# Pair interactions: other sizes and order of the first loads, sums in quarters, and another order of the last y parts

**Profiler page.** How to read it: one execution, slowest core, us unless ns; L and a number is a source line. 1 busy time by engine, 2 the same in 40 slices (tenths; PEclk the granted TensorE clock), 3 DMA queues, 4 the chain that set the end, 5 groups by cost and what they waited for, 6 DMA issues and landing times.

```text
span 598.8 us, 26146 instructions
## 1 busy us (share of the span) xinstructions
PE 579.0 (97%) x10320; PEld 269.5 (45%) x10320; DVE 566.3 (95%) x496; ACT 505.9 (84%) x4121; POOL 358.8 (60%) x82
## 2 busy tenths in 40 slices
PE   4999999999999999989999999998999999999996
PEld 1334345345544546434454554533555454533452
DVE  3999999999999999999999999999999999999991
ACT  0399999999089999999639999999926999999981
POOL 1664737764976473673787365666487746376630
PEclk9899999999999999999999999999999999999999
DMA  8995051407301325033800403321650050600000
GB/s 341 420 412 190 3 190 62 138 24 284 126 20 38 143 74 195 3 143 124 281 23 20 153 29 118 149 92 54 217 208 3 21 178 3 230 3 3 3 3 36
DMA packets 13515, 71.24 MB, mean 119 GB/s; under 512 B 1872, under 2 KB 1872, under 8 KB 10832
## 3 DMA queue, kind: packets, MB, share of 16 engines
q1 hardware_dynamic: 10512, 58.99, 27.2%
q10 hardware_dynamic: 2880, 10.58, 4.4%
HBM read 67.47 MB, written 2.10 MB: 116 GB/s over the span
## 4 chain that ended last, share of the span: by engine, by line
PE 96%; DMA 2%; issue 1%; ACTq 0%; ACT 0%
PE terms L514 72%; PE sums L550 18%; PE y_ps L606 4%; DMA k_sb<-in_k 2%; PE terms L616 1%; PE terms L529 1%; PE y_ps L616 0%; ACT seconds L799 0%; ACTq L771 0%; ACT pair_sums L745 0%; ACT pair_sums L751 0%; ACTq L770 0%; ACTq L769 0%; ACTq L719 0%
## 5 line engine op out<-in xcount | busy, mean ns | idle before, releaser
L738 ACT ACTIVATE batch_products<-batch_products 128x64 f32<-128x64 f32 x2048 | 489.5, 241 | 16.7 <-DVE batch_products L679 14.1
L712 POOL TENSOR_TENSOR firsts<-firsts,seconds 128x2048 f32<-128x2048 f32 x78 | 358.6, 4599 | 220.9 <-DVE seconds L679 220.9
L514 PE MATMUL terms<-x_sb,k_sb 64*32 64x512 f32 x5888 | 448.8, 597 | 10.1 <-DMA k_sb<-in_k 8.7
L738 ACT ACTIVATION_READ_ACCUMULATOR batch_products<-batch_products 128x1 f32 x2048 | 384.5, 188 | 0.0
L514 PEld LDWEIGHTS terms<-x_sb,k_sb 64*32 64x32 f32 x5888 | 153.8, 106 | 191.7 <-issue 87.6
L550 PE MATMUL sums<-firsts,sel_sb 64*32 64x512 f32 (+1 forms) x1456 | 215.1, 593 | 5.0 <-issue 4.8
L679 DVE TENSOR_TENSOR firsts<-terms,quad_x 128x1024 f32<-128x1024 f32 x160 | 194.7, 1217 | 13.0 <-PE terms L514 12.6
L679 DVE TENSOR_TENSOR seconds<-terms,quad_x 128x1024 f32<-128x1024 f32 x160 | 194.6, 1216 | 1.4 <-PE terms L514 0.7
L514 PE MATMUL terms<-k_sb,x_sb 64*32 64x512 f32 x2048 | 176.6, 591 | 0.0
L679 DVE TENSOR_TENSOR batch_products<-terms,batch_x 128x1024 f32<-128x1024 f32 x128 | 155.7, 1217 | 4.8 <-PE terms L514 4.2
L514 PEld LDWEIGHTS terms<-k_sb,x_sb 64*32 64x32 f32 x2048 | 56.4, 106 | 59.2 <-issue 28.7
(11 more groups left out here) (12 smaller groups left out, 17.3 us busy)
## 6 DMA issues: line engine op xcount, KB each, us to landing
inner_x<-in_x_in SPq DMA_DIRECT2D x12, 2048.0 KB, 8.6
x_sb<-in_x SPq DMA_DIRECT2D x32, 512.0 KB, 4.5
quad_x<-in_x_quads SPq DMA_DIRECT2D x24, 512.0 KB, 5.3
batch_x<-in_x_batch SPq DMA_DIRECT2D x4, 1024.0 KB, 7.2
k_sb<-in_k ACTq DMA_DIRECT2D x2, 1536.0 KB, 35.9
k_sb<-in_k ACTq DMA_DIRECT2D x2, 1024.0 KB, 27.6
k_sb<-in_k ACTq DMA_DIRECT2D x2, 768.0 KB, 16.7
out_y<-y_sb ACTq DMA_DIRECT2D x6, 256.0 KB, 4.4
```

The costliest lines, as they stand in the source:

```text
L514: mm = pe.matmul(terms[n % TERM_RING][32 * q:32 * q + 32, h, :], fixed, moving, start=True, stop=True, tile_position=(64 * h, 32 * q), ski ...
L712: nc.gpsimd.tensor_tensor(first, first, second, ALU.add).then_inc(folds_ready, 1)
L738: done = nc.scalar.activation(pair, pair, ACT.Copy, accum_out=batch_sums[:, i, at:at + 1])
```

**Starting point.**

- time, median of 3 runs: 600.66 us (599.82 to 601.2)
- profiled execution, time / span: 600.78 / 598.8 us
- PE, matmuls: 579.0 us busy (97%)
- DVE: 566.3 us busy (95%), 496 instructions
- ScalarE (ACT): 505.9 us busy (84%)
- GpSimd (POOL): 358.8 us busy (60%)
- DVE multiplication, 128x1024: 1217 ns
- POOL fold, 128x2048: 4599 ns
- ScalarE short sum, 128x64: 241 ns, 2048 of them

**Reference program.**

```python
rows, cols = np.triu_indices(32, k=1)
p = feat_emb[:, rows, :]
q = feat_emb[:, cols, :]
pij = jnp.einsum('bpe,dpe,bpd->bp', p, kernel, q)
y = pij @ W.T + b
```

**Modification.** The loads of the kernel's columns get other sizes, and three of them are issued before `sel`, while `ident` and `bias` go to the end, each constant with a semaphore of its own. ScalarE's 16 short sums of a batch unit are issued in four parts of 4 (behind the unit by 1, 2, 2 and 3 places) instead of two of 8 (behind by 1 and 3). The first sum of a new bank is planned 6 places behind the end of the last one instead of 4. In the last tile, the second to last group is folded by POOL too; four y parts, not two, are laid beside units; banks 0 and 1 of output 0 are saved with the bias ahead of the end, the PSUM bank is then used by output 1, and DVE adds the rest of output 0.

```diff
-KERNEL_LOADS = [1, 2, 3, 2, 3, 4, 4, 6, 6]
+KERNEL_LOADS = [1, 1, 2, 2, 3, 4, 4, 6, 8]
-LAG = {"quad": 8, "in": 4, "bank": 4}
+LAG = {"quad": 8, "in": 4, "bank": 6}
-LAST_UNFOLDED = (P - 2, P - 1)
+LAST_UNFOLDED = P - 1
-LAST_Y = {107: 0, 113: 1}
+LAST_Y = {74: (0, 0), 102: (0, 1), 108: (1, 0), 119: (1, 1)}
+LAST_Y_SAVED = max(at for at, (o, _) in LAST_Y.items() if o == 0) + 2
...
-        last_y = (y_ps[:, :], terms[(N * TILES - 3) % TERM_RING][:, 0, :])
+        last_y = (terms[(N * TILES - 3) % TERM_RING][:, 0, :], y_ps[:, :])
...
-            sp.wait_ge(y_saved, 2 * TILES - 1)
+            sp.wait_ge(last_y_added, 1)
             sp.dma_start(out[0, TILES - 1], last_y_sb[0]).then_inc(y_stored, 16)
...
-            def sum_group(t, g):
+            def sum_round(t, g, c):
 
                 nonlocal rounds
                 if folded(t, g):
                     wait_fold(pe, t, g)
+                elif c == 0:
+                    pe.wait_ge(products_ready, products_by(False, t, POS[g, GROUP - 2]))
                 else:
                     wait_products(pe, t, g)
                 pe.wait_ge(rounds_summed, rounds)
                 wait_bank(t, g)
-                for c in range(1 if folded(t, g) else 2):
-                    sum_rows(t, g, c, slice(0, 128), 0, True).then_inc(rounds_summed, 1)
-                    rounds += 1
+                sum_rows(t, g, c, slice(0, 128), 0, True).then_inc(rounds_summed, 1)
+                rounds += 1
...
             remaining = [g for g in SUM_ORDER if tail(last, g)]
-            known = [k for k in Y_PARTS[1] if k != SUM_BANKS - 1]
             for g in remaining[:-2]:
-                sum_group(last, g)
-            pe.wait_ge(products_ready, products_by(False, last, N - 3))
+                sum_round(last, g, 0)
+            sum_round(last, P - 1, 0)
+            sum_round(last, remaining[-2], 0)
+            sum_round(last, P - 1, 1)
             pe.wait_ge(turned_saved, TILES)
-            for k in known:
-                y_part(1, k, k == known[0])
             pe.wait_ge(y_parts_done, parts)
-            for k in known:
-                if k not in LAST_Y.values():
-                    y_part(0, k, False)
-            for g in remaining[-2:]:
-                sum_group(last, g)
+            y_part(1, BANKS - 1, False)
+            y_part(0, BANKS - 1, True)
             pe.wait_ge(sums_saved, SUM_BANKS * TILES)
-            for o in range(2):
+            for o in (1, 0):
                 y_part(o, SUM_BANKS - 1, False).then_inc(last_y_ready, 1)
...
+            dve.wait_ge(y_saved, 2 * TILES - 1)
+            dve.wait_ge(last_y_ready, 2)
+            nc.vector.tensor_tensor(last_y_sb[0], last_y[0], last_y_sb[0], ALU.add).then_inc(last_y_added, 1)
...
-                for e in range(8):
-                    pair = home(t, g, i)[:, part, EMB * e:EMB * e + EMB]
-                    at = 16 * (g - P) + 8 * part + e
+                for e in range(4 * part, 4 * part + 4):
+                    pair = home(t, g, i)[:, e // 8, EMB * (e % 8):EMB * (e % 8) + EMB]
+                    at = 16 * (g - P) + e
                     done = nc.scalar.activation(pair, pair, ACT.Copy, accum_out=batch_sums[:, i, at:at + 1])
-                if part == 1:
+                if part == 3:
                     done.then_inc(batch_units_summed, 1)
...
-            load_k(0)
-            act.dma_start(sel_sb[:], sel).then_inc(consts_landed, 16)
-            act.dma_start(bias_sb[:], bias).then_inc(consts_landed, 16)
-            act.dma_start(ident_sb[:], ident).then_inc(consts_landed, 16)
-            for a in range(1, len(KERNEL_LOADS)):
+            for a in range(3):
+                load_k(a)
+            act.dma_start(sel_sb[:], sel).then_inc(sel_landed, 16)
+            for a in range(3, len(KERNEL_LOADS)):
                 load_k(a)
             act.dma_start(wt_sb[:], wt).then_inc(w_landed, 16)
-            act.wait_ge(consts_landed, 48)
+            act.dma_start(ident_sb[:], ident).then_inc(ident_landed, 16)
+            act.dma_start(bias_sb[:], bias).then_inc(bias_landed, 16)
...
-                    for part in range(2):
-                        if at - 1 - 2 * part >= 0 and ORDER[at - 1 - 2 * part] in BATCH_UNITS:
-                            m = BATCH_UNITS.index(ORDER[at - 1 - 2 * part])
+                    if t == TILES - 1 and at == LAST_Y_SAVED:
+                        save_y(t, 0)
+                    for part, behind in enumerate((1, 2, 2, 3)):
+                        if at >= behind and ORDER[at - behind] in BATCH_UNITS:
+                            m = BATCH_UNITS.index(ORDER[at - behind])
                             if m not in SUMMED_BY_POOL:
                                 sum_batch_unit(t, m, part)
             save_sums(TILES - 1, SUM_BANKS - 1)
-            act.wait_ge(y_stored, 32 * (TILES - 1))
             wait_fold(act, TILES - 1, P - 3)
-            for o in range(2):
-                act.wait_ge(last_y_ready, o + 1)
-                nc.scalar.activation(last_y_sb[o], last_y[o], ACT.Identity, bias=bias_sb[:, o:o + 1]).then_inc(y_saved, 1)
+            act.wait_ge(last_y_ready, 1)
+            nc.scalar.activation(last_y_sb[1], last_y[1], ACT.Identity, bias=bias_sb[:, 1:]).then_inc(y_saved, 1)
```

More of the change, by code:

```diff
@@ L160, in folded @@
 def folded(t, g):
-    return GROUPS[g][0] == "quad" and not (t == TILES - 1 and g in LAST_UNFOLDED)
+    return GROUPS[g][0] == "quad" and not (t == TILES - 1 and g == LAST_UNFOLDED)
 def by_pool(g, i):
@@ L321, in bass_pair_interactions @@
         y_ps = ctx.enter_context(nc.psum_tensor("y_ps", [128, COLS], F32))
-        last_y = (y_ps[:, :], terms[(N * TILES - 3) % TERM_RING][:, 0, :])
+        last_y = (terms[(N * TILES - 3) % TERM_RING][:, 0, :], y_ps[:, :])
         last_y_sb = (y_sb[:, :], seconds[:, (P * TILES - 3) % SECOND_RING, 0, :COLS])
-        consts_landed = sem("consts_landed")
+        sel_landed = sem("sel_landed")
+        ident_landed = sem("ident_landed")
+        bias_landed = sem("bias_landed")
         w_landed = sem("w_landed")
@@ L348, in bass_pair_interactions @@
         last_y_ready = sem("last_y_ready")
+        last_y_added = sem("last_y_added")
         y_stored = sem("y_stored")
@@ L523, in half_turn @@
                     wait_slot(n)
+                    if t == 0:
+                        pe.wait_ge(ident_landed, 16)
                     pe.wait_ge(batch_units_summed, units_summed(False, len(BATCH_UNITS) * (t + 1) - 1))
@@ L624, in beside @@
                 if t == TILES - 1 and at in LAST_Y:
-                    of, item = t, ("y", 0, LAST_Y[at])
+                    of, item = t, ("y", *LAST_Y[at])
                 elif of == TILES - 1 and item[0] == "y":
@@ L641, in _ @@
                     if (t, at) == (0, min(SLOTS)):
-                        pe.wait_ge(consts_landed, 48)
+                        pe.wait_ge(sel_landed, 16)
                     begun = beside(t, at)
@@ L762, in save_y @@
                     act.wait_ge(y_stored, 16 * (2 * t + o))
-                act.wait_ge(y_parts_done, BANKS * (2 * t + o + 1))
+                act.wait_ge(y_parts_done, BANKS * 2 * t + (BANKS * (o + 1) if t < TILES - 1 else BANKS - 2))
+                if 2 * t + o == 0:
+                    act.wait_ge(bias_landed, 16)
                 nc.scalar.activation(y_sb[:, :], y_ps[:, :], ACT.Identity, bias=bias_sb[:, o:o + 1]).then_inc(y_saved, 1)
-                act.wait_ge(y_saved, 2 * t + o + 1)
-                act.dma_start(out[o, t], y_sb[:, :]).then_inc(y_stored, 16)
-            load_k(0)
-            act.dma_start(sel_sb[:], sel).then_inc(consts_landed, 16)
-            act.dma_start(bias_sb[:], bias).then_inc(consts_landed, 16)
-            act.dma_start(ident_sb[:], ident).then_inc(consts_landed, 16)
-            for a in range(1, len(KERNEL_LOADS)):
+                if t < TILES - 1:
+                    act.wait_ge(y_saved, 2 * t + o + 1)
+                    act.dma_start(out[o, t], y_sb[:, :]).then_inc(y_stored, 16)
+            for a in range(3):
+                load_k(a)
+            act.dma_start(sel_sb[:], sel).then_inc(sel_landed, 16)
+            for a in range(3, len(KERNEL_LOADS)):
                 load_k(a)
             act.dma_start(wt_sb[:], wt).then_inc(w_landed, 16)
-            act.wait_ge(consts_landed, 48)
+            act.dma_start(ident_sb[:], ident).then_inc(ident_landed, 16)
+            act.dma_start(bias_sb[:], bias).then_inc(bias_landed, 16)
             for t in range(TILES):
```

**After the run.** Run time went down by 1.6%.

The changed kernel takes 590.87 us (590.50 to 591.39, 4 runs), the kernel before 600.79 us on the same chip; the ratio is 0.9838 with a 95% interval of 0.9821 to 0.9855, so 9.9 us are gone.

What follows compares the result with a forecast made beforehand. DVE's 496 multiplications were taken to set the pace, with PE behind it; 600.7 less 3.0 (start), 1.0 (middle) and 3.9 (end), plus 0.5 (loop), gave 593.3 us; predicted 593.2, range 591.2 to 596.2.

Steps and rivals of the forecast that it cites:

- the start: Before DVE is in step: the second load, halved and issued 1.7 us earlier, arrives about when PE needs it; 3.0 us saved, lastingly.
- the middle: Around 268 us, where DVE idles 1.34 us for a bank's save: quarters and the bank's lag of 6 save 1.0 us.
- the end: Behind the last product: fewer y parts and rounds, two waits covered, less 0.2 us for POOL's fold; 3.9 us saved.
- The forecast's 0.66: PE's granted clock in the kernel before, two products after the load wait, where DVE idles another 0.48 us.
- 0.5 for the loop: Last tile's loop: two y parts move in, 1.7 us of PE time mostly fitting its slack; 0.5 us lost.
- the 0.2 us set aside for it: At the end: POOL's added fold should end near 585.7 us, just as PE reaches that round; 0.2 us lost.
- the round that left: Behind the last product: one of four rounds of sums leaves, saving 0.9 us.
- two y parts: Behind the last product: two y parts, 0.86 us each, leave the end, saving 1.7 us.
- its two waits: Behind the turn: PE's waits for the copy (0.77 us) and the last save (0.70) get covered, saving 1.4 us.
- The other side: Second load still after 13 us, clock dips, bank rounds and y parts crowd PE: about 601 us; no separate chance given.

**Why the prediction was right in direction and short in size.**

**The main cause.** The 9.9 us come from three places: the start, one sum in the middle of each tile, and the end. At the start PE no longer waits for the second load of the kernel's columns. At the end two products with W move into the loop, one round of sums goes, and two waits are covered by other work. In the middle, in each tile (an order of 124 units and a turn), PE came to the first sum over rows of the last of three banks, and had to wait until ScalarE had saved the bank before. The greater lag moves this sum from place 99 to place 100 of the order (with two others, which show no wait). With the old lag put back alone the kernel took 593.7 us in place of 590.9; with that move alone in the kernel before it took 597.3 in place of 601.0. With the old loads put back it took 593.1, with the new loads alone 598.0 in place of 601.0. With the old end put back it took 594.3. The end (3.4 us, by putting it back), the lag (3.7) and the loads (3.0, both by making them alone in the kernel before) add up to 10.1 us, the whole of the gain within the spread of the runs. Issuing ScalarE's 16 short sums in four parts (quarters) and not two (halves) is worth nothing that the times show: with the halves put back the kernel took 590.96 us. The traces show two differences that cancel there: in the last tile DVE's products took 0.6 us longer with halves, where PE waits for ScalarE's early save of an output, and at the turn of tile 1 (where PE transposes the batch sums) DVE's step was 0.6 us shorter.

**The step that failed: the middle was sized at 1.0 us, and its mechanism was put down to quarters and lag together.** The prediction named the right event, PE at the first sum of a bank that ScalarE has not saved yet, and sized it by one row, DVE's 1.34 us of idle time around 268 us. It happens once in each of the four tiles. The view of waits of the kernel before had it in one line (waits between 30 and 584 us: us in total, times, the longest):

```profile
DVE batch_products L679 <- PE terms L514: 4.2, 4, 1.3
```

Four times, 4.2 us in total: that was the number for the sum. In its place the runs showed 0.54, 1.43, 1.41 and 1.18 us of DVE's time in the four tiles, 4.6 us, of which the lag made alone in the kernel before won 3.7 us, and the lag put back alone in the changed kernel cost 2.8 us. The cause is the lag alone. ScalarE's order puts the same 16 short sums ahead of the save, in quarters as in halves (they run up to the save without a gap: the last starts at 265.21 us before and at 261.47 after, the save at 265.45 and 261.71). So the quarters did not bring it forward: with the old lag, in tile 1, the save starts 0.17 us ahead of DVE's 99th product with halves (the kernel before) and 0.16 us ahead of it with quarters (the changed kernel with the old lag). With halves and the new lag PE had no idle time at the bank either.

**Why one place is enough.** DVE sets a pace of 1.13 us per unit. Where PE waits 1.51 us for the save, the buffer that it fills next arrives 1.4 us late. With the sum behind one more unit, PE fills that buffer first and comes to the bank about when the save ends: in tile 1 the save ends at 262.27 us and the sum starts at 262.37, with 0.16 us of idle time left. DVE's next two steps are 0.08 and 0.09 us over its pace.

**Right: the start, 3.0 us forecast, 2.2 to 3.0 measured.** The forecast was that the second load would arrive before PE needs it, and that this stays saved. PE no longer waits 3.44 us for the second load of columns, now half as large and ahead of the constants. DVE waits for no load later, as was said. But not all of it stays: at DVE's eighth product the old loads cost 3.3 us in the kernel before and 2.7 us when put back into the changed one, and 1.0 us of the 2.7 comes back at the turn of tile 1, where PE stops only with the new loads. Behind the wait TensorE's clock can fall: in the kernel before it is recorded as 1.00 from 12 to 14 us, while PE stands idle, and as 0.50 from 16 to 18 us, the lower of its two levels, 1.2 GHz (windows: busy time of PE, PEld, DVE, ScalarE and POOL with instructions, then the granted clock and the DMA share):

```profile
12.00:14.00 2.00, 0.18 (x8) 0.18 (x16) 0.35 (x1) 0.00 (x0) 1.57 (x1) 1.00 1.02 419
14.00:16.00 2.00, 2.00 (x33) 0.60 (x26) 0.91 (x1) 0.00 (x0) 2.00 (x1) 0.78 1.01 414
16.00:18.00 2.00, 2.00 (x32) 0.81 (x24) 1.54 (x2) 0.00 (x0) 0.97 (x1) 0.50 1.05 419
```

With the new loads it is 1.00 in all five stretches of 2 us from 12 to 22 us. The fall doesn't follow every such wait: in the profiled execution with the old loads put back PE stands idle for 3.44 us too, and the clock is 1.00 in the same five stretches. The forecast's 0.66 is the mean from 15 to 20 us in the kernel before. The Trainium skill ("TensorE: Matmul & The Clock Gate", section "What's actually happening") says that the array's clock is gated between 2.4 and 1.2 GHz by how busy PE has been; the rows agree in that 0.50 stands behind an idle stretch, and in no stretch from 12 to 22 us with PE kept fed. The two queues shared the DMA engines: up to 14 us, in the kernel before, the queue of x (q1) and that of the columns and constants (q10) moved (packets, MB, share of the engines)

```profile
q1 hardware_dynamic: 810, 3.51, 65.4%
q10 hardware_dynamic: 769, 1.19, 23.3%
```

and PE went on at 13.82 us, behind the second load of 512 KB. The Trainium skill ("DMA: Bandwidth & Descriptors", section "Queues, rings and completion order") has each DMA engine take packets from its queues in turn. The trace agrees: the packets are nearly equal in number, the bytes are not. Of the 1579 packets 544 are under 512 bytes; in the changed kernel, with two of the three constants moved to the end, 270 of 1414 are, and the second queue moved 1.57 MB in the same time. What the smaller load and the moved constants are worth each was not measured.

**Right: the end, 3.9 us forecast less 0.5 for the loop, 3.4 net; the old end put back costs 3.4.** That the two agree so well is in part luck. Both terms were a little off, in opposite directions. The two y parts (products of a saved bank with W) that moved into the loop cost nothing: the last tile's products take 142.47 us with them and 142.44 without. The end itself saves 3.6 to 3.7 us; with the old end put back PE's stop at the turn of tile 1 was shorter, which hides a part. POOL's added fold (575.04 us, 4.58 us long) ended at 579.62 us, ahead of PE, which reached that group's round (one sum of 8 matmuls) at 580.16, so the 0.2 us set aside for it were not needed. But each of the three rounds now waits for the one before: they take 3.48 us (578.99 to 582.47), which is 0.9 us over three times 0.86, where four rounds in two pairs took 3.84 us, 0.4 over. So the round that left was worth 0.4 us and not 0.9; with 1.7 us for two y parts and 1.5 for two waits this gives the 3.6 us. The forecast's terms for the end, as written, add up to 3.8 us and not 3.9 (its two waits, 0.77 and 0.70 us, are 1.5 and not 1.4), and its whole sum gives 593.3 us where 593.2 is forecast; neither bears on the miss.

**The other side did not come about.** It was that the second load lands late all the same, the clock dips, and the moved sums and y parts crowd PE until DVE loses some 4 us, for about 601 us. PE did not wait for the second load, the clock did not dip with the new loads, and DVE lost only some tenths in each tile around the moved sum.

**What stays open.** The parts put back one at a time sum to 8.6 us (lag 2.8, halves 0.1, loads 2.2, end 3.4, from unrounded medians) and not 9.9. About 0.5 us of this is the clock's dip, which the old loads put back brought in two of four executions only (593.47 and 593.79 us, where the median is 593.12). For the rest the traces show a term of the right sign that is more than large enough, PE's stop at the turn of tile 1, described last: DVE's step there is 1.43 us over its pace in the changed kernel and 0.86, 0.81, 0.38 and 0.77 us with these four put back, so each run costs less than its part is worth, by 2.9 us in all. What sets the length of that stop was not isolated.

**What to carry to other kernels.**

Before a stall is given a price, count it: one row of a timeline is one execution of a place in a loop, and the line of waits with its total and number of times gives the sum. Where an in-order engine meets another's result in the middle of its stream, moving that instruction behind one more unit of independent work can free nearly the whole wait, here 3.7 us for one place of the order. A first load sized to the first work paid twice here: the wait went, and the clock's dip behind it, about 1 us in 15 of 22 executions, went with it.

A part that is put back and costs nothing can still do something: with the halves put back, 0.6 us lost in one tile and 0.6 us won at another place gave the same time. The steps of the engine that sets the pace, laid beside each other place by place, show this; the total doesn't.

**What the hardware showed that was not expected.**

PE stops inside the turn of tile 1, where it transposes the batch sums, after 55 of 64 recorded matmuls that wait for nothing among themselves, in all five kernels with the new loads: 0.84 us in the changed kernel, 0.27 with the old lag put back, 0.23 with halves, 0.18 with the old end, 0.27 with the new loads alone in the kernel before. It does not show in the three kernels with the old loads. In the changed kernel DVE's next product comes 1.43 us later than its pace, against 0.38 to 0.42 us in the three without the stop:

```profile
291.71 0.35 PE L537 MATMUL terms<-ident_sb,batch_sums 64*32 64x64 f32 x9 [0.84 <-issue]
...
293.15 1.22 DVE L684 TENSOR_TENSOR firsts<-terms,quad_x 128x1024 f32<-128x1024 f32 x1 [1.35 <-PE terms L520]
```

In 4 us around this turn the DMA view has, in each of the five, one packet of an instruction queue, beside a load of x, and none in the other three; of the changed kernel, 289 to 293 us:

```profile
q1 hardware_dynamic: 303, 1.11, 69.3%
q8 instruction: 1, 0.02, 1.5%
```

The Trainium skill ("Runtime: NRT & Kernel Launch", section "Instruction fetch mechanics") says that an engine's instructions are refilled in blocks of 16 KiB by a DMA queue of its sequencer; the trace agrees, with 81 packets and 1.33 MB on that queue in the whole kernel before, 16.4 KB each. That such a block, held up behind x, is what PE waits for is a conjecture, and the traces speak in part against it. Such a packet passes around the turns of tiles 0 and 2 too (150 to 154 and 438 to 442 us in the kernel before, 146 to 150 and 433 to 437 us in the changed one), and PE doesn't stop there. In the changed kernel the packet at the turn of tile 1 passes between 289.25 and 289.5 us, while PE stops at 290.87 us. Which engine's instructions it holds the trace doesn't say, and no run moved it by itself.
